# Moving the second half of the last token chain to later FFN steps, with ScalarE standardising its rows

### Which function is being tuned?

```python
x = x + layernorm(attention(layernorm(x)))          # x: 4 x 1024 x 128, 8 heads
x = x + layernorm(ffn(layernorm(x)))

def ffn(x):
    xf = x.reshape(T, h)
    xn = xf * rsqrt(mean(xf * xf, -1) + eps)
    probs = softmax(xn @ router_w.T)                 # 8 experts
    topk_p, topk_i = top_k(probs, 2)
    ...
    dispatch = order[:, :capacity]                   # 640 rows per expert, in token order
    eout = (silu(xg @ rg) * (xg @ ru)) @ rd          # each expert on its rows
    routed = zeros.at[dispatch].add(eout * weight)
    shared = silu(x @ sg) * (x @ su) @ sd            # on every row
    return shared + routed
```

### What does the change do?

The hooks of half 1 move from steps 1 to 13 of block 0 to steps 1 to 15 of block 0 and 1 to 4 of block 1. ScalarE applies half 1's two standardisations as an Identity with a scale and a bias; GpSimd makes the bias, minus mean times rstd, in two operations. The last group's places of half 0 move ahead by a few, and one `power` on GpSimd moves ahead of a wait.

```diff
 SIDE_0 = paced(group_0())
 SIDE_1 = paced(side_list(CARRY_1, N_HALF - CARRY_EVEN, {5: [OTR[0]], 6: [OTR[1]]}))
 SIDE_EVEN, SIDE_ODD = paced(LIST_EVEN), paced(LIST_ODD)
-LAST_TOKENS = {0: [("xT", 0), ("xT", 1)], 4: [("lg",)], 5: [OTR[0]], 6: [OTR[1]], 8: [("pos",)]}
-LAST_AT = ((18, 1, ("last", "otr", 0)), (19, 1, ("last", "aT", 0)), (20, 2, ("last", "y", 0)), (20, 2, ("last_ln", "y", 0)),
-           (21, 2, ("last_ln", "x1", 0)), (22, 2, ("last_ln", "xf", 0)), (28, 1, ("last", "xT", 0)), (30, 1, ("last", "lg", 0)))
+LAST_TOKENS = {0: [("xT", 0), ("xT", 1)], 2: [("lg",)], 5: [("pos",)], 6: [OTR[0]], 7: [OTR[1]]}
+LAST_AT = ((18, 0, ("last", "otr", 0)), (19, 0, ("last", "aT", 0)), (20, 1, ("last", "y", 0)), (20, 2, ("last_ln", "y", 0)),
+           (21, 2, ("last_ln", "x1", 0)), (22, 2, ("last_ln", "xf", 0)), (28, 0, ("last", "xT", 0)), (29, 1, ("last", "lg", 0)))
 SIDE_7 = paced(woven(maxima(1, 1)[N_HALF - CARRY_ODD:], LAST_TOKENS) + [("mxp", 1, 1), ("rows", 1, 1)], cost_of(LIST_ODD)) + [
     (at_unit(u, p), *use) for u, p, use in LAST_AT]
 assert [use[0] for use in SIDE_7] == sorted(use[0] for use in SIDE_7)
...
             for k in range(3):
                 pool.wait_ge(s_swh, k + 1)
                 pl.tensor_tensor(sw_lo[:, k, :], sw_st[:, k, :], sw_hi[:, k, :], ALU.subtract).then_inc(s_swl, 1)
+            pl.memset(minus[:], -1.0)
             for e in range(E):
                 pl.memset(iota8[:, e:e + 1], float(e)).then_inc(s_late, 1)
             pl.memset(cum[:].rearrange("p t e -> p (t e)"), 0.0).then_inc(s_late, 1)
...
                         in_=xfw[:, t, :], in_offset=None, bounds_check=SLOTS - 1,
                         oob_is_err=False).then_inc(s_scat, 16)
 
-            def scatter(b):
+            def scatter(b, last=False):
                 power(B + 3 * b + 2)
                 pool.wait_ge(s_xf, b + 1)
                 pool.wait_ge(s_slot, b + 1)
...
                     if k == 0:
                         pool.wait_ge(s_scat, SCAT * b + SCAT // 2)
                         hold(pool, s_ppass)
+                if last:
+                    power(B + 3 * (b + 1), slice(0, TH))
                 pool.wait_ge(s_scat, SCAT * (b + 1))
                 pool.sem_inc(s_xfree, 1)
+
+            def shifted(k, ts):
+
+                power(B + 3 * B + k, ts)
+                pl.tensor_tensor(shift[:, ts], mv[:, ts, 0], rstd[:, ts], ALU.mult).then_inc(s_shift, 1)
+                pool.wait_ge(s_shift, 2 * k + 1)
+                pl.tensor_tensor(shift[:, ts], shift[:, ts], minus[:, ts], ALU.mult).then_inc(s_shift, 1)
 
             def standardise(src, dst, at):
 
...
                 clear_max(2 * i + 4, at_odd, SIDE_ODD, 0)
                 scatter(i)
                 first(at_even, SIDE_EVEN, i + 1)
-            scatter(B - 2)
-            for k in range(3):
+            scatter(B - 2, last=True)
+            for k in range(1, 3):
                 power(B + 3 * (B - 1) + k, slice(0, TH))
             scatter_last(0, 0)
-            for k in range(2):
-                power(B + 3 * B + k, slice(TH, T))
+            shifted(0, slice(TH, T))
             scatter_last(0, 1)
+            shifted(1, slice(TH, T))
             power(B + 3 * B + 2, slice(TH, T))
             for k in range(2):
                 scatter_last(1, k)
...
                 scaled(shf[:, b * N + hf * HALF:b * N + (hf + 1) * HALF],
                        psO[:, hf * HALF:(hf + 1) * HALF], 1.0 / (WSCALE * HSCALE)).then_inc(s_shc, 1)
 
+            def last_standardise(stage):
+
+                act.wait_ge(s_shift, 2 if stage == "x1" else 4)
+                if stage == "xf":
+                    act.wait_ge(s_xfree, B)
+                for t in range(TH, T):
+                    src = ysb[:, t, :] if stage == "x1" else x1[:, (B - 1) * T + t, :]
+                    last = nc.scalar.activation(ysb[:, t, :] if stage == "x1" else xf[:, t, :], src, ACT.Identity,
+                                                bias=shift[:, t:t + 1], scale=rstd[:, t:t + 1])
+                last.then_inc(s_lstd if stage == "x1" else s_xf, 1)
+
             end_hooks = [{}, {}]
+            for stage in ("x1", "xf"):
+                b, k = END_AT["std", stage]
+                end_hooks[b].setdefault(k, []).append(lambda stage=stage: last_standardise(stage))
             for i, use in enumerate(END):
                 b, k = END_AT[use[2:]]
                 end_hooks[b].setdefault(k, []).append(lambda i=i, use=use: side_use(AT_END, i, use[1:], None, B - 1))
...
                     statistics(clast, lambda t: ysb[:, t, :], "variance", LN_EPS, False, ts)
                 elif stage == "x1":
                     dve.wait_ge(s_rstd, k + 1)
-                    for t in range(ts.start, ts.stop):
+                    for t in range(ts.start, ts.stop) if h == 0 else ():
                         clast.mark(v.tensor_scalar(ysb[:, t, :], ysb[:, t, :], mv[:, t, 0:1], rstd[:, t:t + 1],
                                                 ALU.subtract, ALU.mult))
                     clast.wait()
+                    if h == 1:
+                        dve.wait_ge(s_lstd, 1)
                     dve.wait_ge(s_xs, 16 * (B + 1) + 16 * b)
                     v.tensor_tensor(x1[:, b * T + ts.start:b * T + ts.stop, :], xs[:, ts, :], ysb[:, ts, :],
                                     ALU.add).then_inc(s_x1, 1)
...
                 else:
                     dve.wait_ge(s_rstd, k + 2)
                     dve.wait_ge(s_xfree, B)
-                    for t in range(ts.start, ts.stop):
+                    for t in range(ts.start, ts.stop) if h == 0 else ():
                         last = v.tensor_scalar(xf[:, t, :], x1[:, b * T + t, :], mv[:, t, 0:1], rstd[:, t:t + 1],
                                                ALU.subtract, ALU.mult)
                         if t < ts.stop - 1:
                             clast.mark(last)
-                    last.then_inc(s_xf, 1)
+                    if h == 0:
+                        last.then_inc(s_xf, 1)
                     dve.wait_ge(s_xf, b + h + 1)
                     statistics(clast, lambda t: xf[:, t, :], "square", RMS_EPS, False, ts)
 
...
 TOK_B = 1 + 2 * T + 1 + 2
 TOK_STEPS = TOK_A + TOK_B + T + 1 + 2 + 1 + 3 + 2
 
-END_AT = {("pos", 0): (0, 1), ("otr", 1): (0, 1), ("aT", 1): (0, 2), ("y", 1): (0, 4), ("ln", "y"): (0, 4), ("ln", "x1"): (0, 6),
-          ("ln", "xf"): (0, 8), ("xT", 1): (0, 9), ("lg", 1): (0, 11), ("pos", 1): (0, 13)}
+END_AT = {("pos", 0): (0, 0), ("otr", 1): (0, 1), ("aT", 1): (0, 5), ("y", 1): (0, 7), ("ln", "y"): (0, 8), ("std", "x1"): (0, 10),
+          ("ln", "x1"): (0, 11), ("std", "xf"): (0, 13), ("ln", "xf"): (0, 14), ("xT", 1): (0, 15), ("lg", 1): (1, 1),
+          ("pos", 1): (1, 4)}
```

More of the change, by code:

```diff
@@ L412, in sandwich_kernel @@
         rstd = sb("rstd", [P, T])
+        minus = sb("minus", [P, T])
+        shift = sb("shift", [P, T])
         lg = sb("lg", [P, T, E])
@@ L541, in sandwich_kernel @@
         s_tok = sem("vector_token_chain")
+        s_shift = sem("row_shift_ready")
+        s_lstd = sem("last_rows_standardised")
         s_last = sem("vector_last_token_chain")
```

### Where does the old version spend its time?

How to read it: one execution, slowest core, us unless ns; L and a number is a source line. 1 busy time by engine, 2 the same in 40 slices (tenths; PEclk the granted TensorE clock), 3 DMA queues, 4 the chain that set the end, 5 groups by cost and what they waited for, 6 DMA issues and landing times.

```text
span 942.1 us, 17616 instructions
## 1 busy us (share of the span) xinstructions
PE 848.5 (90%) x6275; PEld 417.9 (44%) x6275; DVE 722.0 (77%) x1688; ACT 550.4 (58%) x802; POOL 271.1 (29%) x276
## 2 busy tenths in 40 slices
PE   3679899999999999999899999999889999998863
PEld 1133344345334434434443443444346677764433
DVE  7987787776898788689588769862587778876993
ACT  6945446645645665564565555446545677767650
POOL 7310421001412062130215133025233024444763
PEclk9789999999999999999999999999889999999997
DMA  6500640110030040012003003000201123304211
GB/s 182 159 24 2 182 135 1 31 39 1 1 90 2 2 105 11 1 32 61 3 7 93 1 1 76 16 5 13 69 6 33 50 79 115 105 29 139 77 35 34
DMA packets 52746, 48.18 MB, mean 51 GB/s; under 512 B 5577, under 2 KB 41296, under 8 KB 52666
## 3 DMA queue, kind: packets, MB, share of 16 engines
q1 hardware_dynamic: 49338, 42.39, 16.5%
q0 software_dynamic: 3328, 4.73, 1.6%
HBM read 20.72 MB, written 16.02 MB: 39 GB/s over the span
## 4 chain that ended last, share of the span: by engine, by line
PE 62%; DVE 21%; issue 7%; ACT 4%; POOL 2%; DMA 2%; SPq 1%; DVEq 0%; ACTq 0%; POOLq 0%
PE psX L1358 11%; PE psX L1309 10%; PE psS L1384 9%; PE psS L1385 8%; DVE mxh L1704 5%; PE psS L1435 3%; DVE KL L1695 3%; PE psS L1436 2%; PE psS L1437 2%; DVE probs L1918 2%; DVE bst L1570 2%; PE psS L1387 2%; PE psX L1435 2%; PE psX L1437 2%; PE psX L1436 2%
## 5 line engine op out<-in xcount | busy, mean ns | idle before, releaser
L1704 DVE TENSOR_REDUCE mxh<-psX 128x1 f32<-128x512 f32 x496 | 321.4, 686 | 92.5 <-PE psX L1312 60.0
L1045 ACT ACTIVATE probs<-psS 128x1024 f32<-128x1024 f32 x256 | 260.4, 1025 | 204.1 <-PE psS L1387 152.5
L1384 PE MATMUL psS<-Q,K 128*128 128x512 f16 x512 | 194.7, 380 | 4.5 <-issue 3.6
L1309 PE MATMUL psX<-K,Q 128*128 128x512 f16 x496 | 181.0, 386 | 14.9 <-DVE mxh L1704 7.5
L1385 PE MATMUL psS<-Q,K 128*128 128x512 f16 x512 | 194.3, 380 | 0.0
L1358 PE MATMUL psX<-probs,V 128*32 128x512 f32 x1024 | 136.4, 605 | 0.1
L1309 PEld LDWEIGHTS psX<-K,Q 128*128 128x128 f16 x496 | 46.2, 98 | 118.2 <-issue 47.5
L769 POOL TENSOR_TENSOR rstd<-vare,mhalf 128x4 f32<-128x4 f32 (+1 forms) x27 | 36.1, 1336 | 178.1 <-DVE vare L1582 165.4
L1387 PEld LDWEIGHTS psS<-devS,both_of 128*128 128x128 f16 x576 | 56.2, 98 | 68.9 <-issue 1.1
L1384 PEld LDWEIGHTS psS<-Q,K 128*128 128x128 f16 x512 | 50.3, 98 | 71.0 <-issue 21.1
L854 POOL MEMSET Q<- 1x2048 f16 x12 | 21.6, 1798 | 185.8 <-PE psX L1280 185.4
(11 more groups left out here) (254 smaller groups left out, 1619.8 us busy)
## 6 DMA issues: line engine op xcount, KB each, us to landing
xs<-in_L_attn_x_dram SPq DMA_DIRECT2D x8, 512.0 KB, 4.4
Q<-Q SPq DMA_DIRECT2D x16, 256.0 KB
K<-K SPq DMA_DIRECT2D x16, 256.0 KB
K<-KL SPq DMA_DIRECT2D x16, 256.0 KB
y_dram<-xfw SPq DMA_DIRECT2D x8, 512.0 KB, 5.6
xg_dram<-xfw SPq DMA_DIRECT2D x5, 528.0 KB, 6.0
K<-xg_dram SPq DMA_DIRECT2D x8, 330.0 KB, 3.1
Q<-in_L_ffn_rg_dram SPq DMA_DIRECT2D x8, 256.0 KB, 2.7
```

Of the source, the lines that this page charges most:

```text
L1045: nc.scalar.activation(probs[:, u % 8, :], psS[u % 2][:], ACT.Exp, scale=SCALE).then_inc(s_exp, 1)
L1309: last = mm(dst, Q1[:, hd, qt * P:(qt + 1) * P], K1[:, hd, h * HALF:(h + 1) * HALF], start=True, stop=not pieces)
L1384: mm(o, K1[:, hd, kt], Q1[:, hd, cols], start=True, stop=False)
L1704: v.tensor_reduce(mxh[:, a, g * TH + qt % TH, h:h + 1], src, AX_X, ALU.max).then_inc(free, 1)
```

### How long did it take before?

| | before |
|---|---|
| median of 3 runs | 944.11 us (944.09 to 944.21) |
| the profiled execution's own time | 943.78 us |
| span of its profile | 942.1 us |
| mean granted TensorE clock | 0.972 |
| PE busy (TensorE matmul) | 848.5 us, 90% |
| DVE busy (VectorE) | 722.0 us, 77% |
| ACT busy (ScalarE) | 550.4 us, 58% |
| POOL busy (GpSimd) | 271.1 us, 29% |

### What was predicted before the run?

VectorE was taken to set the pace of block 0's first ten steps. 6.5 us less there and 1 us for the clock, with 2 us given back in block 1, made 5.5 us less: 938.6 us, range 935.5 to 942.2.

### What happened to the run time?

Change in run time: -0.36%.

| | before | changed |
|---|---|---|
| median of 7 runs | 943.9 us (941.08 to 944.21) | 940.2 us (938.37 to 940.83) |
| the profiled execution's own time | 943.78 us | 938.37 us |
| span of its profile | 942.1 us | 936.6 us |
| mean granted TensorE clock | 0.972 | 0.973 |

The ratio of the times is 0.9964, with a 95% interval of 0.9951 to 0.9976: faster by 3.7 us. The profiled execution of the changed kernel is the fastest of its seven, so its span lies 5.5 us under that of before.

A forecast was written before the change was run, and what follows sets the result against it.

The forecast's parts named there:

- The first ten steps of block 0 get 6.5 us shorter: FFN block 0, steps 0 to 9: some 22 us in place of 28.4, so 6.5 us less.
- 3 us of slow clock: Part of the 22 us kept for steps 0 to 9 of block 0: perhaps 3 us of lowered TensorE clock.
- Positions and attention: Half 0's positions and half 1's attention on VectorE in steps 0 to 9 of block 0: about 3 us kept.
- the statistics: Statistics work kept in steps 0 to 9 of block 0: 1.5 us.
- The second drop of the clock goes: TensorE's clock fall in 690 to 700 us of block 0 should go as well, worth perhaps 1 us.
- About 4 us of vector work hides beside the down projections: Block 0 from step 10: TensorE needs about 2.2 us a step against VectorE's 1.4, hiding about 4 us.
- I give back 2 us in block 1: Half 1's logits and positions move into block 1, whose step 1 has no down projection: 2 us lost.
- ScalarE's passes: ScalarE, idle for much of block 0, can take the eight 128x128 passes, though each delays the activations behind it.
- the experts' rows arrive late: Slots delayed 12 us more by GpSimd's scatters and ScalarE waits: expert 0 starts 9 us late, about 947 us; slower 0.10.

### Why was the prediction right in direction and range, and wrong in several of its parts?

**The main cause** of the measured gain is the new steps of half 1's hooks, and they are worth far more than the change as a whole: with the new steps alone the kernel took 934.23 us against 944.0 us, 9.8 us faster, while the whole change gave 3.7 us. The rest was given back by its two other parts: the changed kernel took 936.64 us with the last attention group's places put back, and 935.73 us with VectorE standardising again, against 940.2 us as it is. By the ratios, which take out that the runs stood beside different medians of before, the new steps alone give 10.0 us and each of the two other parts costs 3 to 4 us.

**"The first ten steps of block 0 get 6.5 us shorter": right in direction, too small, and the mechanism only in part.** From step 0 to step 10 they went from 28.4 us to 18.0 us (676.35 to 694.36), 10.4 us less. The term mis-sized most is the "3 us of slow clock" kept for the stretch behind the start: the clock was 1.00 from 670 to 700 us. Positions and attention added 1.9 us and not 3, the statistics 1.2 us and not 1.5, and a wait for TensorE at step 8, which added 0.65 us, was in no term. The prediction said that VectorE sets the pace of these steps. It saw TensorE run dry but gave the wait no name, and in the first five of them the order of TensorE's work did the harm. Before, the transposes of half 1's attention stood one step behind the work that VectorE had to do first; TensorE waited 3.29 us there with the next steps' matmuls behind, and those ran at half clock, so that VectorE in its turn stood 2.63 and 1.08 us waiting for them. Moving only these transposes from step 2 to 3 and half 0's positions from step 1 to 0 took 4.4 us off (939.59 us), with nothing beside a down projection and nothing on ScalarE; in the profiles the first five steps went from 15.08 to 10.82 us by it, and the other 1.8 us down to 9.04 are the projection and its statistics, which stay at step 4 there. With the transposes at step 2 and the positions at step 1 again, and all else as changed, the kernel took 941.34 us, only about 1 us more than the changed kernel; in the one profile of it TensorE waited 3.28 us and the clock stayed up. So the wait is shown to be the cause in the kernel before; how its cost divides between the wait and the clock behind it differs between executions and stays open. The Trainium skill, "TensorE: Matmul & The Clock Gate", section "Step-by-step: what each phase is for", says that only weight loads are pulled ahead and matmuls stay in program order; the trace agrees, with no matmul of the following steps in those 3.29 us.

**"The second drop of the clock goes": right where it stood, but one can come back later.** With only the transposes and half 0's positions moved, the clock still fell to 0.69 and 0.63 in 690 to 700 us, during the normalisations at steps 6 and 8; in the changed kernel it is 1.00 there. With the same steps and only the last group's places put back it fell to 0.79 and 0.87 in 705 to 715 us. What the drop is worth was not measured by itself.

**"About 4 us of vector work hides beside the down projections": not separately shown.** Half 1's hooks from the transposes on one step later than before, and half 0's positions one step earlier, with none moved for the down projection's sake, took 937.23 us, and the new steps alone 934.23 us, 3.0 us less (4.0 us by the ratios; they ran beside medians of before of 943.24 and 944.0 us). That difference holds the down projection beside the normalisations, the second fall of the clock and the move of routing into block 1 together. Steps 10 to 15 of the changed kernel became longer, 16.5 us (694.36 to 710.82) in place of 14.4 us (701.13 to 715.55), since the normalisations now stand in them.

**"I give back 2 us in block 1": wrong.** Block 1 took 28.83 us with half 1's logits and positions in it, against 28.93 us without. With the down projection its steps are bound by TensorE, where VectorE before stood idle for 0.70 to 1.01 us in each of steps 3 to 8; in the changed kernel it has no such wait until step 8, so the moved work went into that idle time.

**ScalarE's passes: the delay was named and given no price.** Four passes of 128x128 take 1.65 us on ScalarE against 1.11 us on VectorE, and the next step's Silu is behind them in ScalarE's order. VectorE then stood idle for 1.33 and 2.53 us waiting for that Silu, 3.9 us against the 2.2 us that it was spared. The second pass was late as well: GpSimd was issuing four scatters until 701.0 us, 0.6 us past the variance that it needed (ready at 700.40 us), and then took 2.4 us for the power and the bias (to 703.38 us). So the relief of VectorE became a wait of VectorE, and block 0 was 1.3 us longer for it (34.47 us against 33.17 us with VectorE standardising). The kernel lost more than that, 4.5 us by the medians (940.2 against 935.73 us) and 3.6 us by the ratios. One piece of the rest is seen: TensorE waited 1.36 us at the end of block 0 in all three profiles with ScalarE's passes, and in one of them the clock then fell and block 1 took 30.49 us in place of 28.83. Whether that is all of the rest stays open. The Trainium skill, "ScalarE: Activation LUTs", section "What ACT_TABLE_LOAD costs", gives 280 ns + 0.833 ns per element with one pointer operand, some 93 ns for another, and an overlap of 93 ns back to back; an estimate from that page is 387 ns a pass, and the trace has 1.65 / 4 = 0.41 us.

**The last attention group was left out of the sum.** The prediction took the earlier places of half 0 as free. In the three profiles of kernels that have them the first FFN step begins at 676.35, 674.09 and 675.83 us, in the five without between 672.71 and 673.33 us. Routing two places earlier stands straight behind the transposes that it reads, TensorE waits 0.39 us for the vector pass between them, and in two of the three (676.35 and 675.83 us) the clock then fell to 0.66 in 615 to 620 us.

**The rival, "the experts' rows arrive late", did not come about, but came close.** The slots were ready at 721.15 us, 9.1 us later than before and not 6; the row load began at 735.88 us and, at the median of 3.0 us from issue to landing in this profile, was there near 738.9 us, 1.3 us before the first transposes of its rows (740.23 us).

So the total came out near the forecast (940.2 us against 938.6 us) by luck: a gain taken too small, and a cost in block 1 that did not come, met two costs taken as nothing.

### What carries over to other kernels?

Where an engine works in order, as TensorE did in its 3.29 us of waiting here, a small operation that waits for another engine stops all that stands behind it: before moving work to cheaper steps, look for the wait row with the small operation's name, and put one independent step more between its producer and it. An engine at 58% is no free helper if what is behind the new work in its order feeds the engine that was to be relieved; price the delay of the next instruction, not the busy time. And time the parts of a change apart: here one part gave 9.8 us and the two others took most of it back.

### What did the runs show of the hardware that was not expected?

The same wait of TensorE left the clock in two states. After 3.29 us of waiting at the transposes the kernel before ran at half clock (0.64 granted in 680 to 685 us); after 3.28 us at the same place, in the changed kernel with the two early hooks put back, the clock stayed at 1.00. In the last group it fell to 0.66 in two profiles and stayed at 1.00 in a third with the same order of matmuls, with TensorE busy 4.61 of the 5 us ahead in all three; what the engine did just before was sixteen routing matmuls of 8 columns, 1.92 us, behind a wait of 0.39 us. And behind waits of 1.36 and 0.47 us around the end of block 0, which three profiles have, it fell in one of them. So the same idle stretch has two prices here: with the clock up, the 3.28 us of waiting made the first five steps 1.0 us longer (10.05 against 9.04 us), and the slow clock behind a wait came only in some profiles.
